# Splitting the last slot tile and the last token tile by column halves in a layer of banded attention and a mixture of experts

**Trace summary.** One profiled execution on the slowest core, in us unless ns is written; L12 is line 12 of the kernel. 1 busy time (PEld: TensorE's weight loads), 2 busy tenths in 40 slices (PEclk: granted clock), 3 DMA queues, 4 the chain that ended last, 5 costly groups with the idle time before them and its releaser, 6 DMA issues.

```text
span 526.5 us, 11289 instructions; the slowest of 8 cores (523.1 to 526.5 us)
## 1 busy us (share of the span) xinstructions
PE 463.9 (88%) x4333; PEld 244.7 (46%) x4333; DVE 324.2 (62%) x667; ACT 282.7 (54%) x396; POOL 276.2 (52%) x298
## 2 busy tenths in 40 slices
PE   0999989999999999999999995459999999999930
PEld 0756744444445445444444453425555555555510
DVE  8487766665766676667654578721211766766784
ACT  0134249998676777667789844002222354454463
POOL 8203017668687777776788890042224545544330
PEclk9999899999999999999999998559999999999985
DMA  8999923999989797629977189958457699989773
GB/s 146 175 191 193 180 98 33 110 112 109 135 124 140 120 160 128 140 37 133 206 127 165 61 266 330 299 173 270 123 144 216 193 262 279 270 258 280 218 244 120
DMA packets 27051, 91.69 MB, mean 174 GB/s; under 512 B 3376, under 2 KB 3764, under 8 KB 26104
## 3 DMA queue, kind: packets, MB, share of 16 engines
q0 software_dynamic: 12304, 44.87, 51.3%
q1 hardware_dynamic: 12968, 39.81, 23.6%
q10 hardware_dynamic: 1728, 6.29, 3.7%
HBM read 94.38 MB, written 35.39 MB: 246 GB/s over the span
## 4 chain that ended last, share of the span: by engine, by line
PE 76%; ACT 9%; DVE 6%; DMA 6%; POOL 1%; issue 1%; POOLq 0%
PE mp L1053 26%; PE wb L736 18%; ACT ES L1074 8%; PE sp L772 7%; PE pv L786 5%; PE pv L789 4%; DMA XB<-xfm 3%; PE mp_t L1036 3%; PE mp L959 3%; PE wb L743 2%; PE wb L699 2%; PE wt L832 1%; DMA ys<-YB 1%; PE mp_g L1025 1%; DMA YP<-ys,RI 1%
## 5 line engine op out<-in xcount | busy, mean ns | idle before, releaser
L618 POOL TENSOR_TENSOR ES<-ES,CB 128x256 bf16<-128x256 bf16 (+1 forms) x160 | 140.3, 888 | 110.0 <-ACT ES L1074 109.1
L1074 ACT ACTIVATE ES<-sp 128x1024 bf16<-128x1024 f32 (+2 forms) x160 | 145.9, 954 | 46.0 <-PE sp L772 45.4
L1053 PE MATMUL mp<-EW,XGT 128*128 x624 | 143.2, 384 | 0.0
L1184 ACT CAST YB<-mp 128x1024 bf16<-128x1024 f32 x39 | 39.5, 1012 | 111.9 <-PE mp L1053 107.4
L1053 PEld LDWEIGHTS mp<-EW,XGT 128*128 128x128 bf16 x624 | 60.1, 99 | 66.6 <-issue 3.4
L645 POOL DMA_INDIRECT XG<-x1s,RI x39 | 37.1, 952 | 85.4 <-PE mp_t L1036 51.3
L1672 DVE COPY XGT<-mp_t 128x1024 bf16<-128x1024 bf16 x39 | 27.0, 692 | 78.7 <-PE mp_t L1036 78.0
L786 PE MATMUL pv<-ES,VB 128*64 128x512 bf16 (+2 forms) x448 | 64.6, 314 | 0.0
L789 PE MATMUL pv<-ES,CB 128*64 128x512 bf16 (+2 forms) x448 | 61.8, 307 | 0.0
L772 PE MATMUL sp<-QP,KB 64*128 64x512 bf16 (+2 forms) x448 | 53.7, 310 | 3.1 <-ACT ES L1074 2.7
L736 PE MATMUL wb<-XB,WQ 128*64 128x512 bf16 x384 | 45.7, 380 | 0.0
(11 more groups left out here) (198 smaller groups left out, 622.2 us busy)
## 6 DMA issues: line engine op xcount, KB each, us to landing
ewb<-ewt POOLq DMA_DIRECT2D x6, 2048.0 KB, 25.6
EW<-ewb SPq DMA_DIRECT2D x6, 2048.0 KB, 18.8
ys<-YB SPq DMA_DIRECT2D x39, 256.0 KB
XR<-xstd SPq DMA_DIRECT2D x16, 512.0 KB, 9.3
out<-ZA ACTq DMA_DIRECT2D x12, 512.0 KB, 4.5
XB<-xfm POOLq DMA_DIRECT2D x8, 512.0 KB, 22.7
x1s<-AT SPq DMA_DIRECT2D x16, 256.0 KB, 11.4
EW<-ewt POOLq DMA_DIRECT2D x2, 2048.0 KB, 20.2
```

Source lines behind the costliest of these rows:

```text
L618: e.tensor_tensor(v, v, m, ALU.mult).then_inc(s_mask, 1)
L1053: i = e.matmul(mp[a % 2][:, 512 * half:512 * (half + 1)], XGT[a % 2][:, 128 * ci:128 * (ci + 1)], EW[:, DynSlice(v + (1024 * ci + 512 * ha ...
L1074: e.activation(dst, src, AF.Exp, scale=0.125).then_inc(s_sr[n % 2], 1)
L1184: e.copy(YB[a % 2][:], mp[a % 2][:]).then_inc(s_yr, 1)
```

**Timings so far.**

| | us |
|---|---|
| median of the runs (lowest, highest) | 529.08 (528.0, 529.27) |
| the profiled execution's own time | 528.26 |
| span of core 4 in it, first to last instruction | 526.5 |
| time outside the span | 1.8 |
| last matmul of the kernel ends | 504.15 |
| from there to the end of the span | 22.3 |

**Computes.**

```python
logits = xf @ gate_w.T
w, sel = jax.lax.top_k(logits, TOP_K)             # TOP_K = 2 of 8 experts
w = jax.nn.softmax(w, axis=1)
expert_out = jnp.einsum('nc,edc->ned', xf, expert_w)
out = jnp.einsum('ne,ned->nd', w_full, expert_out)
x = _layernorm(x + out, axis=-1)
```

**Patch.** The last slot tile (a = 38) and the last token tile (t = 15) are handled in two column halves of 512. All other tiles are as before.

- PE: for slot tile 38 the loop over the halves is outside: 8 matmuls for columns 0 to 511, then 8 for columns 512 to 1023. `s_y` is raised after each half.
- ACT: two copies of 512 columns in place of one of 1024, each with its own wait and its own raise of `s_yr`.
- SP: two stores of 128 rows x 512 columns of bfloat16 (128 KB, 1 KB per row) in place of one. Both raise the same semaphore, and the gathers of token tile 15 wait for 16 more.
- POOL: the second gather of tile 15 raises its own semaphore `s_yg2`. DVE's `first_choice(15)` waits for 16 of `s_yg[15]`.
- DVE: `second_choice(15)` is two instructions of 512 columns. The statistics follow without a semaphore of their own. At the end DVE normalises columns 0 to 511 in one `tensor_scalar` (subtract the mean, multiply by the reciprocal deviation).
- ACT: `normalise2(15)` normalises only columns 512 to 1023. Then ACT waits for that and issues their store itself. SP stores columns 0 to 511. Each is 256 KB, 2 KB per row.

```diff
+        for half in range(2):
+            e.wait_ge(s_yr, NS + half)
+            cols = slice(512 * half, 512 * (half + 1))
+            e.dma_start(y_d[128 * (NS - 1):128 * NS, cols], YB[(NS - 1) % 2][:, cols]
+                        ).then_inc(s_yd[(NS - 1) % 2], 16)
...
+        e.wait_ge(s_o2, 1)
+        e.dma_start(out_d[128 * (NT - 1):128 * NT, 0:512], sums_of(NT - 1)[:, 0:512]
+                    ).then_inc(s_out[(NT - 1) % 3], 16)
...
-            e.wait_ge(s_yd[0], 16 * ((n + 1) // 2))
+            e.wait_ge(s_yd[0], 16 * ((n + 1) // 2) + (16 if n == NS else 0))
...
+                landed = s_yg2 if (t, k) == (NT - 1, 1) else s_yg[t]
...
+            if a == NS - 1:
+                for half in range(2):
+                    for ci in range(NC):
+                        i = e.matmul(mp[a % 2][:, 512 * half:512 * (half + 1)],
+                                     XGT[a % 2][:, 128 * ci:128 * (ci + 1)],
+                                     EW[:, DynSlice(v + (1024 * ci + 512 * half), 512)],
+                                     start=(ci == 0), stop=(ci == NC - 1))
+                    i.then_inc(s_y, 1)
+                continue
...
+            e.copy(YB[a % 2][:, 0:512], mp[a % 2][:, 0:512]).then_inc(s_yr, 1)
+            e.wait_ge(s_y, NS + 1)
+            e.copy(YB[a % 2][:, 512:1024], mp[a % 2][:, 512:1024]).then_inc(s_yr, 1)
...
+            rows = sums_of(t) if t < NT - 1 else sums_of(t)[:, 512:1024]
+            e.activation(rows, rows, AF.Identity, bias=RF[:, st + 1:st + 2], scale=scale).then_inc(s_o, 1)
...
+        e.wait_ge(s_o, NT)
+        e.dma_start(out_d[128 * (NT - 1):128 * NT, 512:1024], sums_of(NT - 1)[:, 512:1024]
+                    ).then_inc(s_out[(NT - 1) % 3], 16)
...
-            e.wait_ge(s_yg[t], 32)
+            e.wait_ge(s_yg[t], 32 if t < NT - 1 else 16)
...
+        t = NT - 1
+        st = R_ST + 16 * (t % 3)
+        e.wait_ge(s_z1, t + 1)
+        e.wait_ge(s_yg2, 16)
+        for half in range(2):
+            cols = slice(512 * half, 512 * (half + 1))
+            step(e.scalar_tensor_tensor(sums_of(t)[:, cols], second_rows(t)[:, cols], RF[:, R_W2 + t:R_W2 + t + 1],
+                                        sums_of(t)[:, cols], ALU.mult, ALU.add))
+        for half in range(2):
+            e.wait_ge(s_v, cv.n - 1)
+            step(e.bn_stats(RF[:, st + 6 * half:st + 6 * (half + 1)], sums_of(t)[:, 512 * half:512 * (half + 1)]))
+        e.wait_ge(s_v, cv.n)
+        step(e.bn_aggr(RF[:, st + ST_MEAN:st + ST_VAR + 1], RF[:, st:st + 12]))
+        e.wait_ge(s_v, cv.n)
+        e.tensor_scalar(RF[:, st:st + 1], RF[:, st + ST_MEAN:st + ST_MEAN + 1], -1.0, None, ALU.mult).then_inc(s_vr, 1)
+        e.wait_ge(s_rstd, NT + t + 1)
+        e.tensor_scalar(sums_of(t)[:, 0:512], sums_of(t)[:, 0:512], RF[:, st + ST_MEAN:st + ST_MEAN + 1],
+                        RF[:, st + ST_RSTD:st + ST_RSTD + 1], ALU.subtract, ALU.mult).then_inc(s_o2, 1)
```

More of the change, by code:

```diff
@@ L425, in build_program @@
     s_yg = [sem(f"expert_rows_gathered{i}") for i in range(NT)]
+    s_yg2 = sem("last_second_choice_gathered")
     s_z1 = sem("first_choice_added")
@@ L429, in build_program @@
     s_o = sem("out_tile_ready")
+    s_o2 = sem("last_out_left_half_ready")
     s_out = [sem(f"out_stored{i}") for i in range(3)]
@@ L547, in sync_program @@
         converted_load(7)
-        for a in range(NS):
+        for a in range(NS - 1):
             e.wait_ge(s_yr, a + 1)
             e.dma_start(y_d[128 * a:128 * (a + 1), :], YB[a % 2][:]).then_inc(s_yd[a % 2], 16)
-        for t in range(last_beside, NT):
+        for half in range(2):
[3 more added lines that the diff above has]
+                        ).then_inc(s_yd[(NS - 1) % 2], 16)
+        for t in range(last_beside, NT - 1):
             e.wait_ge(s_o, t + 1)
             e.dma_start(out_d[128 * t:128 * (t + 1), :], sums_of(t)).then_inc(s_out[t % 3], 16)
+        e.wait_ge(s_o2, 1)
+        e.dma_start(out_d[128 * (NT - 1):128 * NT, 0:512], sums_of(NT - 1)[:, 0:512]
+                    ).then_inc(s_out[(NT - 1) % 3], 16)
         for i in range(3):
-            e.wait_ge(s_out[i], 16 * len(range(i, NT, 3)))
+            e.wait_ge(s_out[i], 16 * len(range(i, NT, 3)) + (16 if i == (NT - 1) % 3 else 0))
     def gpsimd_program(e):
@@ L660, in gather_results @@
                 col = R_SI + 16 * k + t
+                landed = s_yg2 if (t, k) == (NT - 1, 1) else s_yg[t]
                 e.indirect_dma_start(dst, None, y_d[0:128 * n, :],
-                                     IndirectOffsetOnAxis(ap=RI[:, col:col + 1], axis=0)).then_inc(s_yg[t], 16)
+                                     IndirectOffsetOnAxis(ap=RI[:, col:col + 1], axis=0)).then_inc(landed, 16)
         e.wait_ge(s_x1d, 256)
@@ L1183, in results @@
                 e.wait_ge(s_yd[a % 2], 16 * (a // 2))
-            e.copy(YB[a % 2][:], mp[a % 2][:]).then_inc(s_yr, 1)
+            if a < NS - 1:
+                e.copy(YB[a % 2][:], mp[a % 2][:]).then_inc(s_yr, 1)
+                return
+            e.copy(YB[a % 2][:, 0:512], mp[a % 2][:, 0:512]).then_inc(s_yr, 1)
+            e.wait_ge(s_y, NS + 1)
+            e.copy(YB[a % 2][:, 512:1024], mp[a % 2][:, 512:1024]).then_inc(s_yr, 1)
         def normalise2(t):
@@ L1193, in normalise2 @@
             e.wait_ge(s_st, t + 1)
-            e.activation(sums_of(t), sums_of(t), AF.Identity, bias=RF[:, st + 1:st + 2],
-                         scale=scale).then_inc(s_o, 1)
+            rows = sums_of(t) if t < NT - 1 else sums_of(t)[:, 512:1024]
+            e.activation(rows, rows, AF.Identity, bias=RF[:, st + 1:st + 2], scale=scale).then_inc(s_o, 1)
         def out_rows(t):
@@ L1706, in vector_program @@
             variance2(t)
-            if t + 1 < NT:
-                first_choice(t + 1)
+            first_choice(t + 1)
+        t = NT - 1
[16 more added lines that the diff above has]
+                        RF[:, st + ST_RSTD:st + ST_RSTD + 1], ALU.subtract, ALU.mult).then_inc(s_o2, 1)
     with nc.Block() as block:
```

**Outcome.** New time over old: 0.9965, so close to no change.

The changed kernel takes 526.85 us (median of 19 runs, lowest 525.6), beside 528.87 us for the kernel before in the same series. The ratio of the undisturbed runs is 0.9965, 95% interval 0.9952 to 0.9979: 1.85 us less, between 1.1 and 2.5. The forecast was 1.9 us less and 527.2 us.

What follows compares the result with a forecast made beforehand. The chain of waits in the last 22 us, about 10 of 22.3 us transfers, was taken as the bound. Terms 0 - 1.1 + 0.1 - 0.9 = -1.9 us took the median from 529.08 to 527.2 us, range 526.2 to 528.4.

Steps and rivals of the forecast that it cites:

- What bounds the tail: Last 22 us: the chain of waits counts, about 10 of 22.3 us are transfers, DMA engines 91% busy from 505 to 511.
- Part A: Last slot tile in halves: right copy 0.22 us earlier, offset by the DMA queue; 0, bounds -0.3 and +0.5 us.
- a landing moved by more than 0.5: Sign of a wrong prediction: store of `ys` seen landed over 0.5 us away from 6.35 us behind the last matmul.
- Part B: One semaphore for each gather of tile 15: first sum runs before the second gather is seen; -1.1 us.
- Part C: Second sum of tile 15 in halves: two instructions take 1.44 us against 1.284; +0.1 us, bounds 0 and +0.25.
- Part D: Normalising and storing tile 15 in halves on DVE with SP, and ACT: -0.9 us, bounds -0.5 and -1.25.
- rival 1: Tile 15's gather packets mix or core 0 decides: sum -0.9 us, 528.2; chance 0.22 together with the small packets.
- rival 2: All parts of the tail's change pay: sum -2.8 us, 526.3; chance 0.13.
- rival 3: Right half's slot tile store waits behind queued transfers, tile 15's gathers 3.5 us later: +1.6 us, 530.7; 0.05 with anything slower.
- rival 4: ACT reaches the last slot tile's right copy late and its halves save nothing: the 0 taken; no chance of its own.

Runs made afterwards that it cites:

- e1: The changed kernel with the last slot tile whole again (one group of matmuls, one copy, one store); ratio to the kernel before 0.9968.
- e9: e6 with own buffers for the sums and statistics of tiles 14 and 15, and tiles 12 to 14 stored after tile 15's gathers land; ratio 0.9928.
- e5: The changed kernel with tile 11's store issued by SP behind the two stores of the last slot tile; ratio to the kernel before 0.9971.
- e6: e1 with tile 11's store issued by SP behind the last slot tile's store; ratio to the kernel before 0.9967.
- e10: e9 with the last slot tile in halves; ratio to the kernel before 0.9938.
- e3: The kernel before with only a semaphore of its own for the second gather of token tile 15; ratio to the kernel before 0.9987.
- e11: e9 without the deferring: own buffers kept, but tiles 12 to 14 stored as soon as ready; ratio to the kernel before 0.9949.

**Why the prediction was right, and where it was not.**

The time, the sign and the size came out: -1.9 us forecast, -1.85 measured, between -1.1 and -2.5. That the two agree to 0.05 us is luck, as the interval alone is 0.7 us to either side. In the profiled execution the mean tail is 1.4 us shorter: S3 and S5 gave 2.2, and S1 and S2 took 0.85 back, which e1 shows in S1 without the halves too. Point by point:

- **What bounds the tail.** As read from the earlier trace rows: transfers, with the DMA engines 91% busy between 505 and 511. e9 shows how strongly: moving four stores (tiles 11 to 14) out of the way, with the buffers for it, takes the ratio from 0.9965 to 0.9928, about as much again as the whole change.
- **Part A, 0 forecast, 0.1 of cost measured, within the scatter.** The value was right, its reason only in part. That the landing hangs on the bytes in front is borne out by e5 and e6. But if they alone hid the earlier copy, the halves would have gained with tile 11's store moved behind them, and in e5 and e10 they did not. Why is open. PE took as long as forecast for its last two slot tiles, 6.91 us (498.31 to 505.22) against 6.92. The prediction named a landing moved by more than 0.5 as a sign of being wrong. On the slowest core it stands 6.47 behind the last matmul (505.86 + 5.83 - 505.22), against about 6.38; as the mean of eight cores S1 moved by 0.58, from 6.07 to 6.65. e1, without the halves, shows 6.56 too, so this is not the halves' doing. The steps for the copies were off. The right copy ends 0.42 earlier and not 0.22 (0.62 behind the last matmul, against 1.04), since I put the two 512-column copies end to end at 0.59, and ACT starts one 0.05 to 0.1 before the one ahead of it ends (L1208 at 504.74 while L1221 runs from 503.60 for 1.24). A 1 KB packet cost about what I had worked out, 49 ns. In a stretch of 0.5 us of the changed kernel's core 7 most packets are of this kind: the 118 of SP's queue take 0.583 x 0.5 x 16 = 4.66 us. That is 40 ns each with the short semaphore writes among them, and 48 if these took nothing, as 123 - 26 = 97 packets are of 1 KB.

```profile
DMA packets 126, 0.11 MB, mean 223 GB/s; under 512 B 26, under 2 KB 123, under 8 KB 126
...
q1 hardware_dynamic: 118, 0.10, 58.3%
```

  Perfetto Trace Analysis in the Trainium skill (section DMA Optimizations) warns of DMAs under 2 KB, which I took for the 1 KB packets. Their time bears out a small overhead only: 40 to 48 ns against the 87 of a 2 KB packet, about half for half the bytes. The landing is later with these stores once tile 11's is out of the way, S1 4.89 and 5.08 against 4.14 to 4.74. No run shows whether the size of the packets does that.
- **Part B, -1.1 forecast.** The first gather is there earlier than the second, and the first sum starts with it. S3 fell by 1.0 us in e3 alone and by 1.3 as the mean of the kernels with the semaphore against those without (e3 above), so the term was about right. It was right that not every core gets it in full, the path less so: the first sum is hidden in full on four cores of the changed kernel (0, 1, 4, 7) and on none of e3's. On the others it is still in the chain, once behind tile 14's second gather, a path that the prediction does not have. As a time alone it gave 0.7 (0 to 1.3).
- **Part C, +0.1 forecast, 0.00 measured.** S4 is 3.60 with and without halves. The two second sums take 1.42 together (1.44 forecast), and the statistics take 1.21 in the chain in place of 1.30 and 0.04 of waiting. The two cancel exactly; I had counted only half of the second.
- **Part D, -0.9 forecast, -0.92 measured (S5 from 4.69 to 3.77).** The sum is right, one term is not: ACT's 512 columns take 0.81 and not 0.63, as the row that I took was of an instruction with neither scale nor bias read from memory. The three instructions of one column in the changed kernel's timeline show the price of each: 0.30 with a bias from memory (L1115), 0.29 with a scale (L1218), 0.20 with neither (L1117), and twice 0.09 is the 0.18. The difference did not show in the time, as the right half's store was issued at +1.2 (522.46 behind 521.26). With the 0.8 from issue to packets of the earlier trace rows its packets start at about +2.0, when the left half's are just done, at +2.1. So the two stores do behave as one queue of 1.4 us behind the left half's issue.
- **Rivals.** Mixed packets (rival 1), with 0.5 for part B: S3 fell by twice that in e3. Everything pays (rival 2): part B came near its 1.3 in S3, parts A and D did not pay in full. Slower by a queued right half (rival 3), 3.5 us later: the halves cost 0.1 in the kernel as changed and 0.8 in e10 against e9, and no run shows that this cost is rival 3's mechanism. The halves of the slot tile save nothing (rival 4): so it was, though ACT did not reach the right copy late.

What the prediction missed altogether is what the runs found later: S1 and S3 are coupled. Moving tile 11's store behind the slot tile's shortened S1 and made S3 longer (e5, e6), by the wait for one of the three buffers and, as e9 and e11 suggest, by the stores beside the gathers.

**What to carry to other kernels.**

In a tail where transfers and short computations alternate, count the bytes that are in the queue ahead of the chain's transfer before you cut the computation ahead of it: 0.4 us saved on the copy gave nothing. Stores moved behind the last gathers, buffers to allow it, one semaphore per gather for the last two tiles and the split end together brought the kernel to 5.4 us (4.3 to 6.5) below the one before. Give each of two transfers its own semaphore where their consumers are separate instructions. Splitting a final store in two pays by the time that the first half starts earlier, not by the halves running side by side.

**What the hardware showed that I had not expected.**

- An ACT instruction of 512 columns out of PSUM can start 0.1 us before the one ahead of it has ended; two such copies took 1.10 us from start to end, 0.56 and 0.59 each.
- In place on float32 with scale and bias read from memory, 512 columns took 0.81 us on ACT and 1024 took 1.24, while `exp` on 512 columns with neither took 0.63. On one column the three forms differ by 0.09 us for each operand from memory (0.20, 0.29, 0.30).
- With tile 11's store behind them all, two stores of 128 KB in rows of 1 KB landed later than one of 256 KB issued 0.4 us behind the second, 4.89 and 5.08 us against 4.14 to 4.74 in S1, though a packet of 1 KB takes about half the time of one of 2 KB. The smallest distance, 0.15, is within the scatter; the two pairs run side by side show 0.75 and 0.85.
